# Causal mask in attention: a mask product on TensorE replaced by an addition in VectorE's row-maximum pass

## The diff under test

Attention's mask table becomes one of 256 columns, a block of zeros and then the triangle. TensorE no longer multiplies identity by mask; the first score product now starts the bank. VectorE's pass reads the scores and the mask, writes back the negated sum in place in PSUM, and keeps its minimum with 1e30 as the start, which is the negated row maximum. ScalarE's exponentials take the scores with scale -1. VectorE also signals a new semaphore, for which nobody waits, ahead of its pass.

```diff
-        idb = sb("idb", [P, P], BF16)
         msk = sb("msk", [P, 2 * P])
-        mskb = sb("mskb", [P, 2 * P], BF16)
...
+        s_seen = sem("scores_seen")
...
             def exponent(g, par, s):
                 slot, h = s % 4, head_of(s)
                 act.wait_ge(s_mx, g + 1)
-                act.activation(prob[:, slot, 0:2 * P], SB[slot % 2][:, 0:2 * P], ACT.Exp, bias=nmax[:, slot, 1:2],
+                act.activation(prob[:, slot, 0:2 * P], SB[slot % 2][:, 0:2 * P], ACT.Exp, bias=nmax[:, slot, 1:2], scale=-1.0,
                                accum_out=den[:, par, 1, h:h + 1])
-                act.activation(prob[:, slot, 2 * P:3 * P], SB[slot % 2][:, 2 * P:3 * P], ACT.Exp, bias=nmax[:, slot, 0:1],
+                act.activation(prob[:, slot, 2 * P:3 * P], SB[slot % 2][:, 2 * P:3 * P], ACT.Exp, bias=nmax[:, slot, 0:1], scale=-1.0,
                                accum_out=den[:, par, 0, h:h + 1]).then_inc(s_exp, 1)
...
             def row_max(g, slot):
                 dve.wait_ge(s_sc, g + 1)
-                dve.tensor_reduce(nmax[:, slot, 1:2], SB[slot % 2][:, 0:2 * P], AX.X, ALU.max, negate=True)
-                dve.tensor_reduce(nmax[:, slot, 0:1], SB[slot % 2][:, 2 * P:3 * P], AX.X, ALU.max, negate=True).then_inc(s_mx, 1)
+                dve.sem_inc(s_seen, 1)
+                late, early = SB[slot % 2][:, 0:2 * P], SB[slot % 2][:, 2 * P:3 * P]
+                dve.tensor_tensor_reduce(late, late, msk[:], -1.0, -NEG, ALU.add, ALU.min, nmax[:, slot, 1:2])
+                dve.tensor_tensor_reduce(early, early, msk[:, P:2 * P], -1.0, -NEG, ALU.add, ALU.min,
+                                         nmax[:, slot, 0:1]).then_inc(s_mx, 1)
...
             dve.wait_ge(s_const, 16 * (2 + 4 * HC))
-            dve.tensor_copy(idb[:], idf[:])
-            dve.tensor_copy(mskb[:], msk[:]).then_inc(s_cast, 1)
...
-                pe.matmul(out[:, P:3 * P], idb[:], mskb[:], start=True, stop=False, skip_group_check=True)
-                pe.matmul(out[:, 0:2 * P], q[:, P:T], k, start=False, stop=False, skip_group_check=True)
+                pe.matmul(out[:, 0:2 * P], q[:, P:T], k, start=True, stop=False, skip_group_check=True)
                 pe.matmul(out[:, 2 * P:3 * P], q[:, 0:P], k[:, 0:P], start=False, stop=True, skip_group_check=True).then_inc(s_sc, 1)
...
             pe.wait_ge(s_power, 4)
-            pe.wait_ge(s_cast, 1)
...
-    t["causal"] = np.tile(np.where(above, f(NEG), f(0)), (1, 2))
+    t["causal"] = np.concatenate([np.zeros((P, P)), np.where(above, f(NEG), f(0))], axis=1)
```

More of the change, by code:

```diff
@@ L135, in self_attention @@
         s_wlo = sem("w_lo")
-        s_cast = sem("consts_cast")
         s_stack = [sem(f"stacked{r}") for r in range(HC)]
```

## The computation

```python
def _L0_attn_ref(x, Wk, Wq, Wv, Wu, kln_w, kln_b, qln_w, qln_b):
    k = (x @ Wk.T).reshape(b, t, h, s)          # b=32, t=256, h=16, s=32
    q = (x @ Wq.T).reshape(b, t, h, s)
    v = (x @ Wv.T).reshape(b, t, h, s)
    k = _ln(k, kln_w, kln_b)
    q = _ln(q, qln_w, qln_b)
    dot = jnp.einsum('bqhs,bkhs->bhqk', q, k) * scalefactor
    causal = jnp.triu(jnp.ones((t, t), dtype=bool), k=1)
    dot = jnp.where(causal, -jnp.inf, dot)
    attn = jax.nn.softmax(dot, axis=-1)
    out = jnp.einsum('bhqk,bkhs->bqhs', attn, v).reshape(b, t, e)
    return out @ Wu.T
```

## The kernel as it stood

| | |
|---|---|
| Time, median of 3 runs | 4147.27 us (4146.61 to 4148.35) |
| The profiled execution: time, span | 4148.49 us, 4146.7 us |
| Busy in the whole span: TensorE, VectorE, ScalarE, GpSimd | 3865.5, 2730.1, 2663.0, 2141.6 us |
| Mean granted TensorE clock, whole span | 0.981 of full speed |
| Attention's score matmuls run | from 68.0 to 1498.3 us |
| Busy in 740 to 1060 us (320 us, in attention): TensorE, VectorE, ScalarE, GpSimd | 300.99, 255.18, 246.65, 189.52 us |
| Granted TensorE clock in 740 to 1060 us | 1.00 |

### Profiler output for the unedited kernel

How to read it: one execution, slowest core, us unless ns; L and a number is a source line. 1 busy time by engine, 2 the same in 40 slices (tenths; PEclk the granted TensorE clock), 3 DMA queues, 4 the chain that set the end, 5 groups by cost and what they waited for, 6 DMA issues and landing times. The chain is left out here.

```text
span 4146.7 us, 81272 instructions
## 1 busy us (share of the span) xinstructions
PE 3865.5 (93%) x25792; PEld 3381.6 (82%) x25792; DVE 2730.1 (66%) x5826; ACT 2663.0 (64%) x7344; POOL 2141.6 (52%) x2272
## 2 busy tenths in 40 slices
PE   5999999999999969999999999999779999999998
PEld 4888878878888858888888888888668888888887
DVE  5778877877887766777777777777544444444444
ACT  4777777777777745555555555555456666666665
POOL 5566566556556613555555555555534444444443
PEclk9999999999999989999999999999789999999999
DMA  3544544454454434544544544544321111111110
GB/s 107 115 101 91 114 114 91 103 120 95 93 119 107 91 107 112 136 113 109 136 110 111 135 109 117 128 109 123 80 80 38 38 38 39 43 40 38 38 38 33
DMA packets 143957, 379.15 MB, mean 91 GB/s; under 512 B 19924, under 2 KB 24660, under 8 KB 142100
## 3 DMA queue, kind: packets, MB, share of 16 engines
q1 hardware_dynamic: 143908, 378.53, 36.8%
HBM read 126.80 MB, written 50.86 MB: 43 GB/s over the span
## 5 line engine op out<-in xcount | busy, mean ns | idle before, releaser
L1691 DVE TENSOR_TENSOR e_diff<-e_recon_bank,e_xT 128x512 f32<-128x512 f32 x512 | 332.6, 688 | 597.6 <-PE e_recon_bank L47 579.8
L1643 ACT ACTIVATE e_diff<-e_diff,e_dcol 128x256 f32<-128x256 f32 x1024 | 508.5, 498 | 221.4 <-DVE e_diff L1691 221.4
L1023 ACT ACTIVATE r_sT_hi<-r_scores 128x384 fp32r<-128x384 f32 x512 | 252.1, 492 | 470.8 <-DVE r_scores L1132 468.4
L368 ACT ACTIVATE a_prob<-a_scores,a_nmax 128x256 f32<-128x256 f32 x512 | 244.5, 478 | 305.7 <-DVE a_nmax L455 302.2
L304 POOL TENSOR_TENSOR a_rstd<-a_var,a_power 128x16 f32<-128x16 f32 x128 | 386.5, 3019 | 10.0
L1141 DVE TENSOR_TENSOR r_sT_lo<-r_scores,r_sT_hi 128x384 fp32r<-128x384 f32 x512 | 282.2, 551 | 163.2 <-ACT r_sT_hi L1023 163.1
L45 PE MATMUL a_proj<-a_w_hi,a_xt_hi 128*128 128x512 f32 x768 | 323.7, 422 | 68.2 <-DVE a_w_lo L555 32.5
L1606 POOL TENSOR_TENSOR e_h_hi<-e_h,e_ones 128x256 fp32r<-128x256 f32 x256 | 159.3, 622 | 418.7 <-ACT e_h L1636 418.7
L1132 DVE TENSOR_TENSOR r_scores<-r_scores,r_mtab 128x256 f32<-128x256 f32 x512 | 218.2, 426 | 184.7 <-PE r_scores L1296 184.6
L469 DVE TENSOR_TENSOR a_pT_lo<-a_probT,a_pT_hi 128x384 fp32r<-128x384 f32 x512 | 282.4, 551 | 79.5 <-ACT a_pT_hi L375 79.5
L45 PE MATMUL e_recon_bank<-e_h_hi,e_dec_hi 128*128 128x256 f32 x1024 | 294.9, 288 | 34.5 <-POOL e_h_lo L1608 34.4
(11 more groups left out here) (227 smaller groups left out, 13946.1 us busy)
## 6 DMA issues: line engine op xcount, KB each, us to landing
a_stack<-a_qkT SPq DMA_DIRECT2D x384, 256.0 KB, 5.1
r_stack<-r_qkT SPq DMA_DIRECT2D x384, 256.0 KB, 4.3
r_xbuf<-x SPq DMA_DIRECT2D x65, 512.0 KB, 7.1
a_xt_raw<-xT SPq DMA_DIRECT2D x33, 512.0 KB, 7.7
r_ct_raw<-ctxT SPq DMA_DIRECT2D x33, 512.0 KB, 4.8
a_xtok<-x SPq DMA_DIRECT2D x32, 512.0 KB, 8.3
x<-a_x_sb SPq DMA_DIRECT2D x32, 512.0 KB, 5.8
x<-r_xbuf SPq DMA_DIRECT2D x32, 512.0 KB, 3.1
```

What stands on the lines that cost most here:

```text
L368: act.activation(prob[:, slot, 0:2 * P], SB[slot % 2][:, 0:2 * P], ACT.Exp, bias=nmax[:, slot, 1:2], accum_out=den[:, par, 1, h:h + 1])
L1023: act.activation(sT_hi[:, k], SB[k][:, 0:3 * P], ACT.Copy).then_inc(s_shi, 1)
L1643: last = act.activation(diff[:, k, c * T:(c + 1) * T], diff[:, k, c * T:(c + 1) * T], ACT.Square, bias=dcol[:, at:at + 1], accum_out=sq[:, ...
L1691: dve.tensor_tensor(diff[:, k], RB[k][:], xT[:, par, 2 * k:2 * k + 2].rearrange("p c t -> p (c t)"), ALU.subtract).then_inc(s_diff, 1)
```

## Expected

The prediction took TensorE to bound attention: some 60 us saved on the mask matmuls, a third to a half given back through VectorE and ScalarE, about 30 us gained, 4147 to 4117 us, range 4080 to 4180.

## Measured

Change in run time: +1.5%.

The changed kernel takes 4210.02 us (median of 4 runs, 4208.25 to 4211.56), the kernel before 4147.81 us beside it. The ratio is 1.015, with a 95% interval of 1.0132 to 1.0167: slower by 62 us. The profiled execution has a span of 4206.5 us and a mean granted TensorE clock of 0.975. All of the loss lies in attention: its first score matmul starts at 67.8 us, the last one's start moved from 1498.3 to 1558.3 us.

What follows compares the result with a forecast made beforehand.

Steps and rivals of the forecast that it cites:

- TensorE bounds it.: Attention, roughly the first 1,500 us: TensorE sets the pace, busy 301 of 320 us mid-stage, against VectorE 255, ScalarE 247.
- TensorE is relieved of some 60 us.: Attention's scores: dropping one mask matmul per head, 512 in all at about 0.12 us, frees some 60 us of TensorE.
- A pass of 0.1 to 0.25 us more a head, 50 to 130 us of VectorE.: Attention's row maximum: two-source passes writing PSUM, the running minimum, less overlap and a semaphore instruction lengthen VectorE's work that much.
- It can hold this on average.: Attention: VectorE, with 65 us free in 320, can absorb the added 50 to 130 us on average.
- The ring of row maximum, exponential, low rows and their sum: Attention, VectorE and ScalarE in order: a longer maximum lengthens this loop, giving back a third to half of 60 us.
- The strongest way to slower: Attention: pass 0.3 us or more longer, VectorE and ScalarE set the pace, near 4190 us; slower overall given 0.32.

## Review

### Why the prediction was wrong

The forecast was 4117 us (4080 to 4180), faster; measured were 4210 us against 4148, slower. The main cause is one that the forecast has no term for: the new pass makes VectorE's loop over two sequences grow from 253 to 349 instructions (32 increments and 64 accumulator reads more), instructions are then loaded again in each of its passes, and VectorE stands still for 2.3 to 3.1 us at its start. That is about 40 of the 62 us lost. The kernel before with 96 idle increments in that loop, and nothing else changed, lost 43 us (4191.2 against 4148.0 us) with 14 such stalls.

Step by step:

- **"TensorE bounds it."** The step that failed first. It was read from 301 busy us in 320 and from only 2.2 us in which score matmuls wait for exponentials. With the mask product taken off and nothing else touched, the kernel took 4147.9 us against 4148.0: no gain at all. The score matmuls rarely wait because they may run up to two heads ahead; TensorE's waits are at other places of its program, the projections (24.5 us for a VectorE result and 22.9 us for a ScalarE one in 200 to 1380 us) and the transposes of queries and keys (23.4 us for a VectorE result). Without the mask product its waits for the two grew from 71 to 87 us, at the same 45.2 us a sequence: the freed time went there. What set the pace was VectorE and ScalarE waiting for each other, with the row maximum on that path (the fifth point below). A busy share of 94% was not proof of a bound.
- **"TensorE is relieved of some 60 us."** Too much even as work: TensorE's steps where it is not held up went from 1.00 to 0.93 us, which is 36 us over 512 heads, not 60. The estimate gave the 256-column score product about 0.10 us of the 0.29 us from the mask product to the transposes and left 0.12 us for the mask (0.14 by its own terms); that product takes 0.17 us from start to start once the mask product is gone. On the path the saving was 0.
- **A pass of 0.1 to 0.25 us more a head, 50 to 130 us of VectorE.** Right for the latency, too much for the work, and not for the reason given. The start of the pass to VectorE's next instruction grew by 0.10 us at the median (0.06 in the mean), to the exponential by 0.15 us, and VectorE's busy time by 29 us in all. The forecast put it down to the running minimum, at 0.05 us a pass; the passes grew by 0.003 and 0.042 us, and what it did not have are the accumulator reads (0.125 and 0.140 us) behind them.
- **"It can hold this on average."** True of the busy time, and of no use: VectorE was idle a fifth of the stage and still on the path that set the pace.
- **The ring of row maximum, exponential, low rows and their sum.** (The low rows are the low part of the product with the values, which ScalarE copies out and VectorE adds.) Rightly named and wrongly ranked. It was held to give back a third to a half of a gain; in fact it set the pace already. With one reduction over 384 columns in place of two (0.59 in place of 0.65 us to the exponential) the old kernel gained 16 us, at unchanged work for TensorE. The longer pass took 0.64 us more a sequence, some 20 us in all: the second cause, and the 20 us that are left beside the reloads. With the new pass on VectorE and the mask product kept on TensorE the loss was the same, so it is the pass that makes it; the 96 idle increments cost nothing outside the stalls, so it is not its extra increment. Whether the pass counts by the time to the exponential or by VectorE's own work is not separated, and the number of times that it enters per sequence is not measured.
- **"The strongest way to slower", the ring at near 4190 us.** This came nearest, 4190 against 4210 us, in part by luck: it had the ring for 42 us where it took 20, on a pass 0.3 us longer where it was 0.15 us at the median, and it was without the reloads, which took 40.
- **Not seen: the length of the program.** The page before gave a sign that the loops were not loaded again in each pass, 23 instruction packets on that queue in the whole run, but nothing of how long they may grow. The custom pass with one maximum for both tiles, 285 instructions, loads nothing again and takes 4135.4 us against 4145.0 before. So the two-pass form lost the 62 us. The idea itself won nothing either: with one maximum for both tiles and the mask left on TensorE the kernel took 4129.3 us, 6 us less.

The trace shows the stall always right behind the loop's backward branch, five packets of 8,192 bytes a pass, and one of them started in every stall, 2.23 to 2.38 us before VectorE goes on. The Trainium skill, Runtime: NRT & Kernel Launch, section Instruction fetch mechanics, says that most engines hold 512 instructions (TensorE more), filled ahead in order, and that a taken branch to a target outside the current two blocks of 256 forces a fetch before execution can go on. The stall behind the branch agrees with that; on the size the measurement decides: a loop of 285 instructions caused no stall and no packets between 200 and 1,470 us, and one of 349, well under 512, did. Where between them the limit lies, and whether it hangs on where the loop begins, no run here shows.

Settled: the reloads (shown by adding length alone, and by taking it away), TensorE's saving as worth nothing here (shown by doing it alone, and by undoing it: 4214.4 us with the mask product back in the changed kernel). Open in part: why the kernel with the single custom pass comes out 0.3 us a sequence below the kernel before, though its row maximum takes a little longer to reach the exponential (0.68 against 0.65 us at the median). Behind the sum of the low rows the custom pass starts 0.61 us after it and the reduction mostly 0.71 us, which works in that direction; nothing was run to show that it is the reason.

### What to carry to other kernels

After adding instructions to an engine's loop, even ones that cost nothing in themselves, look at whether that loop is loaded once or in each pass (the instruction queue's packets, and "issue" gaps at the loop's start), and count hidden ones such as accumulator reads. An engine that is busy 94% of a stage may still be paced by two others: ask which latency recurs once per unit of work, and take a piece of work off the busy engine alone to see whether it is worth anything. Where a row maximum is on the path, one instruction over 384 columns (0.55 us) is better than two over 256 and 128 (0.42 and 0.28 us). And hold a new form against the old kernel in that same form: beside the kernel before, the single custom pass looks like a gain of 10 us, beside the single reduction it is a loss of 6.

### What was not expected of the hardware

Three semaphore increments a head on VectorE, between a wait and a reduction, cost nothing that can be seen outside the stalls: intervals without the branch stayed at 45.25 us.

Two instructions that read the same scores start at different times behind the same one: in the kernel before, the reduction starts 0.71 us after the sum of the low rows in two thirds of the cases (112 of 168) and 0.61 us in the others; the custom pass starts 0.61 us after it in all 168.

The granted TensorE clock falls behind most of the stalls, and the fall costs nothing that is seen. The changed kernel around one of them, in windows of 6 us (window, its length, PE, PEld, DVE, ACT, POOL busy, clock, DMA share, GB/s):

```profile
1232.00:1238.00 6.00, 5.79 (x34) 4.45 (x33) 5.52 (x19) 3.78 (x12) 2.71 (x6) 1.00 0.99 196
1238.00:1244.00 6.00, 2.95 (x19) 2.31 (x17) 2.94 (x11) 1.74 (x7) 0.00 (x0) 1.00 0.98 220
1244.00:1250.00 6.00, 6.00 (x28) 5.25 (x29) 4.48 (x14) 4.15 (x14) 0.84 (x2) 0.72 1.04 255
1250.00:1256.00 6.00, 5.00 (x33) 4.17 (x32) 4.29 (x14) 5.36 (x18) 4.81 (x4) 1.00 0.41 99
```

The stall is in the second of these stretches, in which TensorE is busy 2.95 of 6 us, still at a granted clock of 1.00 (the 2.4 GHz level). In the stretch behind it the mean granted clock is 0.72, part of it at the lower level, and then 1.00 again. The clock fell so behind 9 of the 14 stalls, for 3.4 to 6.8 us each time. The intervals go by the length of the stall and not by the clock: with stalls of 3.0 to 3.1 us they are 48.92 to 48.96 us where the clock fell and 49.03 and 49.05 us where it did not, with stalls of 2.3 to 2.5 us 48.26 to 48.42 us and 48.31 to 48.38 us.
